# Spreading the preparation of the interaction's weights over the first two tiles of a recommendation tower

## What was changed

The same pieces of work are done, by the same instructions. On TensorE the five `prepare_wlt` and `prepare_gain` leave their place in round 0: the gain's matmuls stand at the end of round 0 and the five pieces in round 1, between steps of tiles 0 and 1. `prepare_b1` stands later in round 0. On VectorE the two `fold`s stand behind the first and the second batch's norms of tile 0, `prepare_mlp` and `fold_sums` behind the third's, `prepare_gain` at the end of round 0, and the five `prepare_wlt` in round 1.

```diff
@@ TensorE @@
                     project(t1, 0)
                     mix_features(t1, 1)
+                if u == 1:
+                    prepare_wlt(0)
...
                     mix_features(t1, 2)
                     project(t1, 1)
+                if u == 1:
+                    prepare_wlt(1)
                 if real(t2):
                     pair_rows(t2)
                 if real(t0):
                     norms(t0, 1)
+                if u == 1:
+                    prepare_wlt(2)
...
+                if real(t1):
+                    project(t1, 2)
...
+                if real(t0):
+                    transposes(t0, 2)
+                if real(t1):
+                    gram(t1, 0)
+                if u == 1:
+                    prepare_wlt(3)
+                if real(t2):
+                    interact_x(t2)
+                if real(t0):
+                    norms(t0, 2)
                 if u == 0:
                     prepare_b1()
-                    prepare_gain()
-                    prepare_wlt(0)
-                    prepare_wlt(1)
-                    prepare_wlt(2)
-                    prepare_wlt(3)
+                if u == 1:
                     prepare_wlt(4)
...
                 if real(t0):
                     dense_project(t0)
+                if u == 0:
+                    prepare_gain()
@@ VectorE @@
             prepare_wsq()
-            fold(0)
...
                 if real(t0):
                     norms(t0, 0)
                 if u == 0:
-                    fold(1)
-                    prepare_mlp()
-                    fold_sums()
+                    fold(0)
...
                     variance(t1, 0)
                     add_bias(t1, 1)
+                if u == 1:
+                    prepare_wlt(0)
                 if real(t0):
                     norms(t0, 1)
                 if u == 0:
-                    prepare_gain()
-                    prepare_wlt(0)
+                    fold(1)
+                if u == 1:
                     prepare_wlt(1)
-                    prepare_wlt(2)
-                    prepare_wlt(3)
                 if real(t1):
                     scale(t1, 0)
                     add_bias(t1, 2)
+                if u == 1:
+                    prepare_wlt(2)
...
                     norms(t0, 2)
                     normalize(t0, 0)
                 if u == 0:
-                    prepare_wlt(4)
+                    prepare_mlp()
+                    fold_sums()
+                if u == 1:
+                    prepare_wlt(3)
...
                     add_bias(t1, 3)
                     scale(t1, 2)
+                if u == 1:
+                    prepare_wlt(4)
...
                     recip_x(t0)
+                if u == 0:
+                    prepare_gain()
```

More of the change, by code:

```diff
@@ L440, in _ @@
                     norms(t0, 1)
-                if u == 0:
-                    prepare_b1()
-                    prepare_gain()
-                    prepare_wlt(0)
-                    prepare_wlt(1)
+                if u == 1:
                     prepare_wlt(2)
-                    prepare_wlt(3)
-                    prepare_wlt(4)
                 if real(t3):
@@ L466, in _ @@
                     norms(t0, 2)
+                if u == 0:
+                    prepare_b1()
+                if u == 1:
+                    prepare_wlt(4)
                 if real(t1):
```

## What the kernel has to compute

```python
e = stack([tbl_f[ids[:, f]] for f in range(26)], axis=1)      # 2048 x 26 x 64, gathered
x = layer_norm(dense @ Wd.T, gd, bd)                           # 2048 x 128
y = layer_norm(einsum('bnd,ed->bne', e, Ws), gs, bs)
y = layer_norm(einsum('bne,pn->bep', y, Wsi), gsi, bsi)        # over the 32 projections p
T = concatenate([x[:, None, :], swapaxes(y, 1, 2)], axis=1)    # 33 vectors of 128
Z = einsum('bnd,bmd->bnm', T, T)                               # all pairs
out = layer_norm(Z[:, TRIL_I, TRIL_J] @ Wl.T, gl, bl) * mask   # 528 -> 512, 384 kept
h = relu(concatenate([out, dense], 1) @ W_top1 + b_top1)
h = relu(h @ W_top2 + b_top2)
return h @ W_top3
```

## Where the time went without the edit

| | |
|---|---|
| time, median of 3 runs | 608.56 us (607.56 to 610.67) |
| the profiled execution's own time, and its span | 609.85 us, 608.0 us |
| TensorE (PE) busy | 523.0 us, 86% of the span |
| VectorE (DVE) busy | 499.1 us, 82% |
| GpSimd (POOL) busy, gathers alone | 400.3 us; idle before them 143.7 us, 122.3 us of it issue |
| ScalarE (ACT) busy | 338.4 us, 56% |
| chain that ended last | PE 40%, POOL 25%, issue 14%, DVE 10% |
| 190 to 580 us: PE, DVE, ACT, POOL busy | 358.9, 338.2, 240.6, 268.6 us of 390 |
| 40 to 60 us: PE, DVE, ACT, POOL busy | 14.4, 11.3, 5.1, 15.1 us of 20 |
| 60 to 80 us: the same | 15.6, 13.4, 8.1, 7.6 us of 20 |
| 80 to 100 us: the same | 13.7, 19.3, 10.5, 13.0 us of 20 |

### Profiler output for the unedited kernel

The page is one execution under the profiler, slowest core; times in us unless marked ns, Lnnn a source line. Parts: engine busy times, 40 slices in busy tenths (PEclk is TensorE's granted clock), DMA queues, the critical chain, the costliest instruction groups (busy, mean ns, idle before and its releaser), DMA issues.

```text
span 608.0 us, 17689 instructions
## 1 busy us (share of the span) xinstructions
PE 523.0 (86%) x6955; PEld 389.3 (64%) x6955; DVE 499.1 (82%) x977; ACT 338.4 (56%) x922; POOL 401.0 (66%) x422
## 2 busy tenths in 40 slices
PE   2466858999998989999999989898998999998996
PEld 1354636585867667675758576667667585857575
DVE  5985599998889796888889898979888898988750
ACT  4003364666566565656566666657574666666642
POOL 6777456777777777777777777777777777760000
PEclk9999997999999998999999999999999999999999
DMA  7311011111111111111111111111111111110000
GB/s 171 109 25 38 17 26 24 36 28 28 38 28 36 28 38 27 36 26 37 27 36 30 27 37 28 37 28 37 27 37 28 37 28 27 29 28 3 1 3 1
DMA packets 22611, 20.23 MB, mean 33 GB/s; under 512 B 12016, under 2 KB 14720, under 8 KB 22528
## 3 DMA queue, kind: packets, MB, share of 16 engines
q0 software_dynamic: 13312, 13.66, 11.7%
q1 hardware_dynamic: 8400, 4.33, 2.7%
q10 hardware_dynamic: 816, 1.11, 0.6%
HBM read 19.07 MB, written 0.01 MB: 31 GB/s over the span
## 4 chain that ended last, share of the span: by engine, by line
PE 40%; POOL 25%; issue 14%; DVE 10%; DMA 5%; ACT 5%; SPq 0%; POOLq 0%; ACTq 0%; DVEq 0%
POOL emb L239 25%; PE b_l L381 7%; PE b_y L326 6%; PE b_mix L314 6%; DMA emb<-in_tbl,idx 4%; PE b_a L305 4%; PE b_z L338 4%; PE b_l L407 3%; PE b_a L296 2%; PE b_l L399 2%; ACT nrm L518 1%; DVE V L869 1%; ACT embt L505 1%; PE b_l L369 1%; PE b_l L414 1%
## 5 line engine op out<-in xcount | busy, mean ns | idle before, releaser
L239 POOL DMA_INDIRECT emb<-in_tbl,idx x416 | 400.3, 962 | 143.7 <-issue 122.3
L851 DVE TENSOR_TENSOR yb<-b_y,bias_y 128x1024 f32<-128x1024 f32 x64 | 78.3, 1223 | 38.7 <-PE b_y L326 36.8
L505 ACT ACTIVATE embt<-b_a 128x512 f32<-128x512 f32 (+1 forms) x64 | 32.7, 512 | 125.9 <-PE b_a L296 125.9
L869 DVE TENSOR_TENSOR V<-yb,rstd_y 128x256 f32<-128x256 f32 x256 | 91.9, 421 | 2.2
L326 PE MATMUL b_y<-mixed,projw 64*128 64x512 f32 x256 | 73.5, 650 | 13.9 <-ACT mixed L524 13.5
L858 DVE TENSOR_REDUCE var_y<-sq 128x32 f32<-128x1024 f32 x64 | 77.1, 1205 | 2.4 <-ACT sq L529 2.4
L305 PE MATMUL b_a<-gram_w,embt 128*128 128x128 f32 x416 | 65.3, 299 | 15.1 <-ACT embt L505 15.1
L314 PEld LDWEIGHTS b_mix<-mix,byn 128*128 128x128 f32 x512 | 65.5, 200 | 16.1 <-issue 13.4
L305 PEld LDWEIGHTS b_a<-gram_w,embt 128*128 128x128 f32 x416 | 56.7, 205 | 29.2 <-ACT embt L505 19.6
L314 PE MATMUL b_mix<-mix,byn 128*128 128x128 f32 x512 | 73.3, 288 | 1.9 <-DVE byn L846 1.7
L524 ACT ACTIVATE mixed<-b_mix 128x512 f32<-128x512 f32 x64 | 38.3, 598 | 58.6 <-PE b_mix L314 58.1
(11 more groups left out here) (134 smaller groups left out, 722.0 us busy)
## 6 DMA issues: line engine op xcount, KB each, us to landing
emb<-in_tbl,idx POOLq DMA_INDIRECT x416, 2.4
dense<-in_r_dense_t SPq DMA_DIRECT2D x16, 128.0 KB, 2.2
V<-in_L_rec_Wl ACTq DMA_DIRECT2D x1, 1056.0 KB, 5.3
w<-in_W_top SPq DMA_DIRECT2D x2, 512.0 KB
w<-in_W_top SPq DMA_DIRECT2D x1, 768.0 KB
out_y<-y_sb SPq DMA_DIRECT2D x16, 0.5 KB
idx<-in_ids SPq DMA_DIRECT2D x1, 195.0 KB, 5.1
wd<-in_L_rec_Wd SPq DMA_DIRECT2D x1, 128.0 KB
```

The source lines that it names most:

```text
L239: pool.indirect_dma_start(out=emb[t % 2][:, f, :], out_offset=None, in_=tables[f], in_offset=bass.IndirectOffsetOnAxis(ap=idx[:, t, f:f + ...
L851: nc.vector.tensor_tensor(yb[c % 2][:, :, :, :].rearrange("e h s p -> e (h s) p"), b_y[:, :, :].rearrange("e h (s p) -> e (h s) p", p=NP), ...
L869: last = nc.vector.tensor_tensor(V[t % 2][:, j2, c, m:m + 2, :, 0:NP].rearrange("e m q p -> e (m q) p"), yb[c % 2][:, j2, 4 * m:4 * m + 8, :],
```

## On the chip

The kernel needs nearly the same time, 0.38% less.

The changed kernel takes 606.92 us (median of 20 runs, 604.45 to 609.1), the kernel before 608.9 us (20 runs, 606.63 to 612.12). The ratio, which goes by the means (606.65 and 608.98 us), is 0.9962 with a 95% interval of 0.9944 to 0.998: about 2.3 us faster, between 1.2 and 3.4 us; the medians lie 2.0 us apart. The profiled run of the changed kernel is its fastest (604.45 us, span 602.7 us), that of the kernel before is one of its slower half (609.85 us, span 608.0 us, the 14th of 20), so the two spans lie 5.3 us apart, more than the medians do.

What follows compares the result with a forecast made beforehand. GpSimd's gathers behind the gate at 101.58 us set the end. VectorE's idle time before it: 8.6 us go, 6.2 stay or are made, 6 are added, +3.6, about 3.2 lasting; 608.6 + 3.2 = 611.8 us, range 606.5 to 615.5.

Steps and rivals of the forecast that it cites:

- The third gate's delays are paid at the end: GpSimd, tile 2's gathers: from its gate at 101.58 us it hardly waits, so a later gate is paid at the end.
- VectorE's new wait of 5.4 us ahead of the first fold: VectorE, first round: free at 17.04 us, it idles until tile 0's first product ends at 22.4 us, 5.4 us.
- 8.6 us of old waits that go: VectorE, first round: most of the 5.40 us wait at 54.03 and about 3 us of smaller waits disappear, 8.6 us.
- the transposition 10 us sooner: VectorE, first round: tile 0's transposition was counted to come about 10 us sooner.
- About 6 us of new waits in the second round: VectorE, second round, before its full stretch from 80 us: moved work on TensorE makes it wait about 6 us more.
- three terms that the forecast named: TensorE, second round: gain's 2.2 us ahead of tile 1's first transposes, pieces of 2.0 and 1.1 us ahead of the projection.
- the strongest way to the other side: TensorE takes short durations (1.1, not 2.1 us) some 8 us sooner; new waits 2 us, about 608 us; no separate chance.

## Looking back

### Why the direction was wrong

**What the forecast said.** It expected 611.8 us, slower by 3.2 us, in a range of 606.5 to 615.5 us. The kernel became faster by 2.3 us, to 606.92 us: just inside the range, at its lower end, and with the change the other way round. A change of less than 0.5%, which this is, had been given a chance of 0.40.

**The main cause of the gain.** Before, the five pieces of the interaction's weights stood in one stretch in round 0, ahead of tile 0's third batch on TensorE. VectorE waited behind that stretch for tile 0 (5.40 us at 54.03 us in the trace, and several smaller waits). Moved into round 1, between steps of tiles 0 and 1, they leave VectorE 3.3 us less idle time in the first round (10.01 to 6.76 us) and add none in the second (6.99 to 6.89 us). Tile 0's last quarter is scaled 3.7 us sooner, and GpSimd's third gate of tile 2, the wait ahead of the third batch of that tile's gathers, opens at 98.04 instead of 101.58 us. With only these pieces moved and the folds left where they were, the kernel took 607.33 us, 0.9966 of before, with that gate at 97.55 us: the gain is that of the pieces and of the gain's matmuls that moved with them. With the pieces in one stretch at the end of round 0 instead, it took 609.88 us, 1.0005 of before, with the gate at 101.69 us (0.9 us of the delay had come before the stretch in that run): they gain only where they are spread.

**The third gate's delays are paid at the end: right, in that direction.** A memset of 2.66 us on GpSimd behind that gate brought the changed kernel from 606.92 to 610.04 us (0.9962 and 1.0013 of before). The reverse is weaker. Without any gate on tile 2 the gathers ran up to 9.7 us ahead, waited 8.13 and 1.44 us at tile 3's gates, and the time was 606.27 us, 0.994 of before, not to be told from the changed kernel's. So the gate is a good mark only while it moves because the engines behind it move.

**VectorE's new wait of 5.4 us ahead of the first fold: right in length, and no loss by itself.** It measured 5.46 us. But it replaced waits that the old order has behind the folds: with the folds back in their old places there were two of 2.48 and 2.80 us instead, 5.3 us in all, and tile 0's transposition started at 50.57 instead of 50.35 us. The forecast charged it in full, against 8.6 us of old waits that go, and came out near the truth in the first round, with 2.4 us less idle time where 3.3 us were measured, and the transposition 10 us sooner where it was 11.7 us.

**About 6 us of new waits in the second round: this is the step that failed.** VectorE's idle time there did not grow; it is 6.99 us before and 6.89 us after. Of the three terms that the forecast named (2.2 + 2.0 + 1.1 = 5.3 us, taken as about 6), the first came: the gain's matmuls (2.01 us) stand ahead of tile 1's first transposes, and VectorE waits 1.89 us there instead of 0.24 us. The two for the pieces did not come: 2.0 us is the duration of the first two pieces together and 1.1 us that of the third, and neither the second projection's sum, which stands behind the first piece (63.80 us), nor the third's (71.17 us) waited at all. And two old waits became shorter by 2.2 us: the one for tile 0's first projection from 3.38 to 2.11 us, the one for the squares behind it from 2.35 to 1.44 us. The forecast laid TensorE's row in front of these sums with the long durations that the kernel before shows at that place:

```profile
68.64 2.08 PE L326 MATMUL b_y<-mixed,projw 64*128 64x512 f32 x4 [0.78 <-ACT mixed L524]
70.65 2.07 PE L314 MATMUL b_mix<-mix,byn 128*128 128x128 f32 x8
```

In the changed kernel TensorE took the short ones from 58.63 us on. This is its timeline there:

```profile
56.03 1.82 PE L314 MATMUL b_mix<-mix,byn 128*128 128x128 f32 x8
58.63 1.13 PE L326 MATMUL b_y<-mixed,projw 64*128 64x512 f32 x4 [0.78 <-ACT mixed L530]
59.69 1.16 PE L314 MATMUL b_mix<-mix,byn 128*128 128x128 f32 x8
60.69 0.60 PE L286 MATMUL b_l<-ident,wsq 128*128 128x128 f32 x4
61.12 0.49 PE L296 MATMUL b_a<-ident,emb 128*128 128x128 f32 x3
61.54 1.16 PE L314 MATMUL b_mix<-mix,byn 128*128 128x128 f32 x8
62.62 1.13 PE L326 MATMUL b_y<-mixed,projw 64*128 64x512 f32 x4
63.69 0.66 PE L286 MATMUL b_l<-ident,wsq 128*128 128x128 f32 x4
```

The seven groups from 58.63 us on take 6.33 us. By the long durations of the same groups in these traces (2.08, 2.07, 1.12, 0.88, 2.07, 2.08 and 1.12 us) they would take 11.42 us. The difference is 5.1 us, of the size of the waits that did not come. For the first of the two shortened waits the durations account in full: the mixing matmuls and the projection ahead of it took 1.82 and 1.13 us instead of 2.08 and 2.08 us, 1.2 us less, and the wait fell by 1.27 us. For the rest it is an estimate, as no run changed the durations alone in the new order. The forecast named the short durations as the strongest way to the other side, at about 608 us, but put its sum on the long ones.

**What the short durations are worth at the end is not settled.** The kernel before with twelve more matmuls in TensorE's waits, whose results nothing reads, had the short durations at that projection too and its third gate at 99.66 us, 1.9 us sooner, but took 611.97 us, 1.0024 of before. With the pieces in one stretch the projection was short as well (1.13 us), and nothing was gained. So the 3.5 us by which the changed kernel's gate came sooner can't be handed on as 3.5 us of time, and the kernel gained 2.3 us.

**TensorE's clock.** The two durations of one form, eight mixing matmuls in 2.08 or 1.16 us, are its two levels, 1.2 and 2.4 GHz: 90 to 96 us in the changed kernel, where they take 2.08 us, has a granted clock of 0.50, and 58.6 to 66 us, where they take 1.16 us, one of 1.00. Up to the first rise the reading is 1.00 with long durations too (46 to 56 us), so there the durations decide. The Trainium skill, page "TensorE: Matmul & The Clock Gate", section on the clock gate, says that the gate lets half or all of the clock's pulses through by how busy the engine has been; this case agrees in what came ahead of the rise. From 49.4 to 56 us the changed kernel's TensorE was busy 5.88 of 6.60 us, with the gain's matmuls (50.41 to 52.36 us) now right behind the dense projection; they both delayed tile 1's first batch and made the stretch denser. The kernel before had 3.44 busy of 7.5 us from 53.5 to 61 us and 6.05 of 7.6 us up to 68.6 us, and its projection still took 2.08 us.

**What else moves the end.** Behind the third gate the granted clock falls again in some profiles for some 4 to 6 us, and a gate of GpSimd behind the fall comes later. In the kernel before it is 0.72 from 228 to 234 us, and GpSimd waits 1.23 us at 233.66 us. With the twelve more matmuls it is 0.72 from 129 to 135 us and from 525 to 531 us, and GpSimd waits 1.06 and 1.55 us. Each of these falls stands right behind a wait of TensorE for a gather, of 1.55, 1.39 and 1.62 us. Not every such wait is followed by one: the changed kernel has one of 1.21 us at 454.09 us and no fall behind it. So a gate that comes sooner can be lost again to one fall.

### What to carry to other kernels

Setup work that is needed only two rounds later should stand where neither tile at hand waits behind it, in small pieces between two tiles' steps: here the same five pieces cost about 2.3 us more in one early stretch and, by the ratios, about 2.6 us in one later one, at the end of round 0. When work moves to another time, cost it with the durations that TensorE will have there, not with those that the old neighbours had; a stretch that becomes denser can nearly halve them (2.08 to 1.13 us for a projection). A gate of a prefetching engine tells the end's time only if the engines that open it moved with it.

### What had not been expected of the hardware

- Twelve matmuls that only fill waits of TensorE brought its short durations forward (1.13 instead of 2.08 us for a projection at 68.5 us) and a later stage's start by 1.9 us, and still the mean of 12 runs was 0.24% above that of before. Seven of them left the projection's duration at 2.08 us.
- A batch that started 2.2 us later on GpSimd was followed by a last gather 4.1 us later, after 350 gathers. Waits of TensorE of 1.1 to 1.7 us for a gather, far from the edit, were in some profiles followed by a few microseconds at a lower granted clock (0.57 to 0.72) and then mostly by a wait of 1.1 to 1.7 us at a gate of GpSimd, in others not. So one profile of this kernel resolves no difference at the end below about 2 us.
- The Trainium skill, page "Perfetto Trace Analysis", section "DMA Instruction — SWDGE (GPSIMD)", says of DMA instructions which GpSimd issues that their recorded end is when the descriptors are written and not when the data has moved. This case agrees: a gather is recorded with 0.94 us, and in the kernel before the one issued at 99.81 us had landed only 3.66 us later, by the chain of work that ended last, when it released TensorE's next transposes (103.51 us).
